# Moving the last join and projection of the attention tail, and handing one residual add and one more tile to GpSimd in each feed-forward round

### What is the reference?

```python
def attn(x):
    xn = x * rsqrt(mean(x * x) + EPS) * norm_w
    q, k, v = xn @ w_q, xn @ w_k, xn @ w_v        # q and k times the rotary factor
    p = softmax(where(causal, q @ k.T / sqrt(16), -inf))
    return x + (p @ v) @ w_o

def ffn(x):
    x_scale = maximum(abs(x).max() / 127.0, 1e-5)  # over all 8 x 1024 x 256 values
    x_int8 = clip(round(x / x_scale), -128, 127)
    return (x_int8 @ weight_int8.T) * x_scale * weight_scale.T + bias

x = layernorm(x + attn(x))
x = layernorm(x + ffn(x))
```

### Which lines change?

In the tail, VectorE makes the join of the next-to-last group (`sT` times `denom_inv`) before it works on the last output tile instead of after it. TensorE runs the first projection job between the two sets of transposes instead of behind both, and turns ten identity tiles (results unused) around the last products with the values. In the feed-forward rounds, GpSimd adds the residual of pair 2 in rounds 0 to 6, where VectorE did, and normalises two tiles of the round before (6 and 7) instead of one (7); ScalarE normalises six instead of seven. GpSimd does these two things at its step i == 3. A new semaphore, `z_added`, counts its adds, and `wait_added` picks the count that stands for a finished pair.

```diff
--- before.py
+++ after.py
@@ -404,6 +404,7 @@
         y_last = sem("y_last")
         o_last = sem("o_last")
         o_pool = sem("o_pool")
+        z_added = sem("z_added")
 
         block = ctx.enter_context(nc.Block())
 
@@ -426,6 +427,13 @@
                 eng.wait_ge(first_k_out, 16)
             else:
                 eng.wait_ge(parts_out, 16 * count - 16)
+
+        def wait_added(eng, g, i):
+
+            if g < NB - 1 and i == 2:
+                eng.wait_ge(z_added, g + 1)
+            else:
+                eng.wait_ge(z_done, 3 * g + ((1, 2, 0, 3)[i] if g < NB - 1 else i + 1))
 
         def wait_read(eng, kind, i, b):
 
@@ -537,7 +545,7 @@
 
                 g, i = divmod(k, 4)
                 if g:
-                    sp.wait_ge(z_done, k - 3)
+                    wait_added(sp, g - 1, i)
                 sp.dma_start(y_bias[:, i], sums[g, :, i]).then_inc(sum_in[i], 16)
 
             def load_max(u, b):
@@ -626,9 +634,9 @@
             every_batch(sp, batch)
 
             def store_half(g, half):
-                sp.wait_ge(o_done, g * 7 + (4 if half == 0 else 6 if g == NB - 1 else 7))
+                sp.wait_ge(o_done, g * 6 + (4 if half == 0 else 6))
                 if half:
-                    sp.wait_ge(*((o_last, 2) if g == NB - 1 else (o_pool, g + 1)))
+                    sp.wait_ge(*((o_last, 2) if g == NB - 1 else (o_pool, 2 * g + 2)))
                 tiles = slice(4 * half, 4 * half + 4)
                 sp.dma_start(out[g].rearrange("(t p) d -> p t d", p=P)[:, tiles], z[g % 4][:, tiles]).then_inc(z_free[g % 4], 16)
 
@@ -807,21 +815,29 @@
                         job(kind, i, of, par ^ other, None, ring_bank(kind, of, i))
 
             every_batch(pe, batch)
+
+            def turn_identity(times):
+
+                for i in range(times):
+                    pe.transpose(banks_b[3][:, (i % 4) * P:(i % 4 + 1) * P], ident[:, :], ident[:, :])
+
+            pe.wait_ge(bank_read, NB * UNITS * NMB)
+            turn_identity(5)
             for m in values_at(STEPS):
                 times_v(NB - 1, 1, m)
+            turn_identity(5)
 
             b = NB - 1
-            pe.wait_ge(bank_read, NB * UNITS * NMB)
             pe.wait_ge(o_read, NB * 8)
             for t in range(4):
                 last = pe.transpose(banks_a[0][:, t * P:(t + 1) * P], o_sb[:, 1, t * P:(t + 1) * P], ident[:, :])
             last.then_inc(last_full, 1)
+            job("wo", 0, b, 1, None, banks_b[0])
             pe.wait_ge(last_normal, 1)
             for t in range(4):
                 last = pe.transpose(banks_a[1][:, t * P:(t + 1) * P], last_s[:, t], ident[:, :])
             last.then_inc(last_full, 1)
-            for i in (0, 1):
-                job("wo", i, b, 1, None, banks_b[i])
+            job("wo", 1, b, 1, None, banks_b[1])
             pe.wait_ge(last_read, 1)
             pe.wait_ge(half_joined, 1)
             for i in (2, 3):
@@ -1021,7 +1037,7 @@
                     act.wait_ge(fln_chain, g * 3 + 3)
                 if g == NB - 1 and i == 2:
                     act.wait_ge(fln_chain, g * 3 + 6)
-                for t in (2 * i, 2 * i + 1)[:2 if i < 3 else 1]:
+                for t in (2 * i, 2 * i + 1) if i < 3 else ():
                     act.activation(z[g % 4][:, t], z[g % 4][:, t], ACT.Identity, scale=z_rstd[g % 2][:, t:t + 1],
                                    bias=z_shift[g % 2][:, t:t + 1]).then_inc(o_done, 1)
 
@@ -1223,6 +1239,8 @@
 
             every_batch(dve, batch)
             b = NB - 1
+            dve.wait_ge(s_in, b * 128 + 96)
+            dve.tensor_tensor(sT[:, 1, 0:CHUNK], sT[:, 1, 0:CHUNK], denom_inv[:, :], ALU.mult).then_inc(joined, 1)
             dve.wait_ge(last_full, 1)
             dve.wait_ge(inverse_out, 16 * (b * 4 + 3))
             o = banks_a[0].rearrange("p (t j w) -> p t j w", t=4, w=VW)
@@ -1231,8 +1249,6 @@
             dve.wait_ge(last_inverted, 1)
             dve.tensor_tensor(last_s[:, :, 64:128].rearrange("p t (j d) -> p t j d", d=DH), o[:, :, :, 0:DH],
                               last_inv.unsqueeze(3).broadcast_to([P, 4, NKV, DH]), ALU.mult).then_inc(last_normal, 1)
-            dve.wait_ge(s_in, b * 128 + 96)
-            dve.tensor_tensor(sT[:, 1, 0:CHUNK], sT[:, 1, 0:CHUNK], denom_inv[:, :], ALU.mult).then_inc(joined, 1)
             job("wo", 0, b, 1, banks_b[0])
             job("wo", 1, b, 1, banks_b[1])
             for i in (2, 3):
@@ -1270,18 +1286,19 @@
                     if i:
                         pair_stats(g, i - 1)
                     dve.wait_ge(acc_read, k + 1)
-                    if last:
-                        dve.wait_ge(biased, i + 1)
-                    else:
-                        dve.wait_ge(sum_in[i], 16 * g + 16)
-                    dve.tensor_tensor(pair, pair, y_bias[:, i].rearrange("p (t n) -> p t n", t=2), ALU.add).then_inc(z_done, 1)
+                    if last or i != 2:
+                        if last:
+                            dve.wait_ge(biased, i + 1)
+                        else:
+                            dve.wait_ge(sum_in[i], 16 * g + 16)
+                        dve.tensor_tensor(pair, pair, y_bias[:, i].rearrange("p (t n) -> p t n", t=2), ALU.add).then_inc(z_done, 1)
                     if i:
                         pair_mean_var(g, i - 1)
                 pair_stats(g, 3)
                 pair_mean_var(g, 3)
 
             def pair_stats(g, i):
-                dve.wait_ge(z_done, g * 4 + i + 1)
+                wait_added(dve, g, i)
                 for t in (2 * i, 2 * i + 1):
                     last = dve.bn_stats(stats[:, t], z[g % 4][:, t])
                 last.then_inc(z_stats, 1)
@@ -1460,22 +1477,32 @@
                 for i in range(4):
                     k = g * 4 + i
                     if last:
-                        pool.wait_ge(z_done, k - 3)
+                        wait_added(pool, g - 1, i)
                         add_bias(g, i)
                     if i == 2 and not first:
                         second_norm(g - 1)
-                        pool.wait_ge(fln_chain, (g - 1) * 3 + 3)
-                        t = TILES - 1
-                        pool.tensor_scalar(z[(g - 1) % 4][:, t], z[(g - 1) % 4][:, t], z_rstd[(g - 1) % 2][:, t:t + 1],
-                                           z_shift[(g - 1) % 2][:, t:t + 1], ALU.mult, ALU.add).then_inc(o_pool, 1)
+                    if i == 3 and not first:
+                        last_tiles(g - 1)
+                    if i == 3 and not last:
+                        pool.wait_ge(acc_read, g * 4 + 3)
+                        pool.wait_ge(sum_in[2], 16 * g + 16)
+                        pair = z[g % 4][:, 4:6]
+                        pool.tensor_tensor(pair, pair, y_bias[:, 2].rearrange("p (t n) -> p t n", t=2), ALU.add).then_inc(z_added, 1)
                 if last:
                     for half in range(2):
                         layer_norm(z_mean_var[par], z_rstd[par], z_shift[par], fln_chain, z_mv, g * 4 + 2 * half + 2,
-                                   ((o_done, (g - 1) * 7),), g + half, NB + g + 2 + half, slice(4 * half, 4 * half + 4))
+                                   ((o_done, (g - 1) * 6),), g + half, NB + g + 2 + half, slice(4 * half, 4 * half + 4))
+
+            def last_tiles(g):
+
+                pool.wait_ge(fln_chain, g * 3 + 3)
+                for t in (TILES - 2, TILES - 1):
+                    pool.tensor_scalar(z[g % 4][:, t], z[g % 4][:, t], z_rstd[g % 2][:, t:t + 1], z_shift[g % 2][:, t:t + 1],
+                                       ALU.mult, ALU.add).then_inc(o_pool, 1)
 
             def second_norm(g):
                 layer_norm(z_mean_var[g % 2], z_rstd[g % 2], z_shift[g % 2], fln_chain, z_mv, g * 4 + 4,
-                           ((o_done, (g - 1) * 7),) if g >= 2 else (), g, NB + g + 2)
+                           ((o_done, (g - 1) * 6),) if g >= 2 else (), g, NB + g + 2)
 
             every_batch(pool, ffn)
```

### What does the profiler show before the change?

One profiled execution on the slowest core, in us unless ns is written; L12 is line 12 of the kernel. 1 busy time (PEld: TensorE's weight loads), 2 busy tenths in 40 slices (PEclk: granted clock), 3 DMA queues, 4 the chain that ended last, 5 costly groups with the idle time before them and its releaser, 6 DMA issues.

```text
span 1190.9 us, 23006 instructions
## 1 busy us (share of the span) xinstructions
PE 1099.4 (92%) x7121; PEld 462.7 (39%) x7121; DVE 971.0 (82%) x3104; ACT 882.7 (74%) x2096; POOL 458.0 (38%) x666
## 2 busy tenths in 40 slices
PE   7689999999999999999999999999999999988573
PEld 4124433443344434443344333443344334323342
DVE  5787788888888888887888888888888888852797
ACT  4157778687778877787768877788868776775697
POOL 2013533335333643453433633364344442233245
PEclk8679999999999999999999999999999999999777
DMA  3544143104430343015220433024301432013276
GB/s 111 172 134 161 47 148 110 38 12 131 136 100 20 107 150 106 24 41 172 94 71 12 130 127 109 21 78 161 110 29 28 156 123 81 12 63 110 59 228 208
DMA packets 80217, 116.94 MB, mean 98 GB/s; under 512 B 21344, under 2 KB 38496, under 8 KB 80096
## 3 DMA queue, kind: packets, MB, share of 16 engines
q1 hardware_dynamic: 78896, 113.38, 30.5%
q10 hardware_dynamic: 1200, 2.10, 0.6%
HBM read 66.18 MB, written 48.48 MB: 96 GB/s over the span
## 4 chain that ended last, share of the span: by engine, by line
PE 69%; issue 8%; ACT 8%; DVE 6%; POOL 4%; DMA 2%; SPq 1%; ACTq 0%; POOLq 0%; DVEq 0%
PE ps_o L755 20%; PE ps_t L737 19%; PE ps_m L723 17%; PE ps_m L708 4%; ACT prob L933 4%; PE ps_m L691 4%; PE ps_m L686 3%; DVE masked L1113 2%; DMA qst<-max_rows 1%; ACT junk L880 1%; PE ps_m L680 1%; POOL z_rstd L1376 1%; SPq L550 1%; DVE maxes L1117 1%; DVE kst L1168 1%
## 5 line engine op out<-in xcount | busy, mean ns | idle before, releaser
L933 ACT ACTIVATE prob<-ps_t 128x512 f32<-128x512 f32 (+3 forms) x1536 | 672.4, 499 | 230.6 <-PE ps_t L737 227.7
L1113 DVE CUSTOM_DVE_ANT_0 masked<-ps_m,causal 128x128 bf16<-128x128 f32 (+3 forms) x1024 | 443.5, 485 | 63.3 <-PE ps_m L723 59.0
L737 PE MATMUL ps_t<-qst,kst 99*128 99x512 bf16 (+3 forms) x1536 | 477.4, 330 | 14.9 <-ACT prob L933 7.5
L723 PE MATMUL ps_m<-kst,qst 96*128 96x512 bf16 (+3 forms) x1536 | 449.3, 335 | 12.0 <-DMA qst<-scratch 10.5
L1117 DVE TENSOR_REDUCE maxes<-ps_m 128x1 f32<-128x512 f32 x512 | 329.3, 684 | 61.3 <-PE ps_m L723 58.7
L1409 POOL TENSOR_SCALAR_AFFINE_SELECT prob<-prob 128x512 f32<-128x512 f32 x256 | 162.9, 636 | 483.7 <-ACT prob L933 483.5
L755 PE MATMUL ps_o<-prob,vst 128*32 128x512 f32 (+3 forms) x3072 | 315.2, 497 | 4.6 <-ACT o_sb L943 2.5
L737 PEld LDWEIGHTS ps_t<-qst,kst 99*128 99x128 bf16 x1536 | 147.6, 97 | 246.3 <-ACT prob L933 162.1
L723 PEld LDWEIGHTS ps_m<-kst,qst 96*128 96x128 bf16 x1536 | 144.1, 99 | 247.2 <-DVE maxes L1113 78.5
L755 PEld LDWEIGHTS ps_o<-prob,vst 128*32 128x32 f32 x3072 | 68.1, 108 | 102.5 <-issue 64.5
L1113 DVE DVE_READ_ACCUMULATOR2_ANT maxes<- 128x1 f32 x1024 | 84.9, 83 | 0.0
(11 more groups left out here) (116 smaller groups left out, 765.3 us busy)
## 6 DMA issues: line engine op xcount, KB each, us to landing
qst<-scratch SPq DMA_DIRECT2D x192, 128.0 KB, 2.9
outputs<-o_sb SPq DMA_DIRECT2D x63, 256.0 KB, 3.1
scratch<-parts SPq DMA_DIRECT2D x15, 768.0 KB, 4.2
sT<-outputs SPq DMA_DIRECT2D x31, 256.0 KB
denom_inv<-inverses SPq DMA_DIRECT2D x31, 256.0 KB
rows<-in_L_attn_x_dram SPq DMA_DIRECT2D x7, 1024.0 KB, 8.6
sums<-xn SPq DMA_DIRECT2D x28, 256.0 KB, 2.4
qkv<-sums SPq DMA_DIRECT2D x28, 256.0 KB, 3.5
```

What stands on the lines that cost most here:

```text
L723: last = pe.matmul(ring[:, n * length:(n + 1) * length], qst[u // 2][0:KROWS, NKV * (u % 2) + j, qt * P:(qt + 1) * P], kst[par][0:KROWS, j ...
L737: pe.matmul(ps_t[:, i % RING, q0:CHUNK], kst[par][:, head, kt * P:(kt + 1) * P], qst[u // 2][:, NKV * (u % 2) + head, c * CHUNK + q0:(c + ...
L933: act.activation(prob[:, n % PROBS, head, q0:CHUNK], ps_t[:, i % RING, q0:CHUNK], ACT.Exp, scale=DH ** -0.5).then_inc(exped, 1)
L1113: last = dve.tensor_tensor_reduce(masked[:, i % 2, m * length:(m + 1) * length], view[:, m, :], causal[:, CHUNK - length:CHUNK], 1.0, NEG, ...
```

### How long did it take before?

| | us |
|---|---|
| Median of 3 runs | 1188.89 (1188.86 to 1195.01) |
| The profiled execution: its own time | 1193.63 |
| The profiled execution: its span | 1190.9 |
| TensorE busy in the span | 1099.4 (92%) |
| VectorE busy | 971.0 (82%) |
| ScalarE busy | 882.7 (74%) |
| GpSimd busy | 458.0 (38%) |

### What was predicted before the run?

The projection was taken to bound the tail, full VectorE and ScalarE the feed-forward rounds. Tail -1.5, round 0 -0.6, six rounds +0.6 and the end +0.2 gave -1.3 us, so 1187.6 us, range 1184.8 to 1190.6.

### Faster or slower?

New time over old: 0.9967, so close to no change.

Over 20 runs the changed kernel took 1191.86 us in the median (1183.72 to 1195.5) and the kernel before 1195.48 us (1188.86 to 1200.98). The ratio is 0.9967, with a 95% interval of 0.9951 to 0.9983: 0.33% faster, 2.0 to 5.9 us on 1195. The three runs of before that stood ahead of the prediction (1188.89) were from the low end of its scatter.

The account below looks back on a forecast made before the run.

Parts of the forecast that it names:

- the ring through GpSimd: Feed-forward rounds: VectorE waits for GpSimd's norm, two tiles, add and gaps, until 6.04 us; six rounds lose 0.1 us each.
- a second tile: GpSimd in feed-forward rounds: first tile ends 3.63 us after the norm's start, a second at 4.60.
- One add of 0.67 us off VectorE: Feed-forward rounds: the change takes one 0.67 us add from VectorE, but the gain is swallowed by GpSimd's ring.
- The tail: Last output tile of attention: the projection bounds; filled hole and clock together counted as 1.5 us sooner.
- -2.3 us if the clock stays at 1.00: Tail case: identity transposes keep TensorE's full clock; chain from 1093.7 ends at 1101.2 instead of 1103.46.
- -0.45 if it falls: Tail case: TensorE's clock falls as before, only the 0.8 us hole is filled; tail ends 0.45 us sooner.
- The 6.9: Tail projection: its 8.08 us would take some 6.9 at full clock, as about 2.4 ran at 0.50.
- the added identity transposes: Tail, TensorE: they may keep the granted clock at 1.00, adding 0.6 us of transposes to the 6.9 us chain.
- held by VectorE's join: Tail: the projection, starting at 1095.38, was held until then by VectorE's join, which ended at 1095.02.
- round 0: First feed-forward round: no norm before it, so it keeps a gain of about 0.6 us.
- three bias adds behind GpSimd's later finish: Last feed-forward round: bias adds queued on GpSimd lose about 0.2 us at the end.
- The danger named for the other side: Seven feed-forward rounds: GpSimd's add and VectorE's traffic stretch by nearly a microsecond each, giving about 1195 us; slower 0.04.

### Why was the prediction wrong?

The forecast was -1.3 us, "within 0.5%", likeliest time 1187.6 us with 1184.8 to 1190.6. The kernel became 0.33% faster (0.17 to 0.49%, 2.0 to 5.9 us), and one trace of each kernel puts the change at -4.8 us. "Within 0.5%" was right, the direction too; the size was about a third of what came. The median, 1191.86 us, also lay above the range, because I had set the forecast on three runs of before at 1188.89, and over 20 runs before stands at 1195.48.

**The gain has two causes of about the same size:** one is that VectorE, which paces the feed-forward rounds, has one residual add less in each of seven of them (a round takes 8.04 us instead of 8.44, 2.0 us over five rounds), the other that the projection in the tail of attention starts earlier and runs at full clock (2.5 us). With the feed-forward part alone the five rounds took 40.2 us against 42.2; with the tail part alone the tail took 16.6 us against 19.1 and the rounds stayed at 8.44. In total time neither part alone could be told from no change (ratios 0.9987, 0.9966 to 1.0008, and 0.9998, 0.9974 to 1.0021), so the split rests on the traces.

**The step that failed: the ring through GpSimd.** The prediction said that the gain of the rounds would be swallowed, since VectorE must wait for GpSimd's norm, two tiles and the add: the add was to end 6.04 us after the norm began, later than the 5.95 at which VectorE took that pair's statistics before. It forecast +0.5 us over five rounds; they brought -2.0. The ring exists, its size was wrong. I priced a second tile at the 0.97 us that the one tile of before took, and added two gaps of 0.09. Two tiles took 1.47 us together, 0.47 less than priced, and the add began 0.04 us ahead of the second tile's end in the record, 0.22 less than the two gaps. The add ended at 5.38, and VectorE came for it at 5.53. With a third tile on GpSimd the add ended at 5.93, VectorE stood 0.34 us waiting for it, and the round was 8.48 us: 0.15 us of room at most is all that the change as made has.

**Why the price was wrong:** 0.97 us is what a tile took that started during an add of VectorE, and not what a tile takes by itself. In the eight traces the 54 tiles that started while VectorE's add ran took 0.93 to 0.99 us, the 44 others 0.55 to 0.57, whatever their place: with one tile on GpSimd and VectorE late, the lone tile took 0.57 us; with two tiles and VectorE's add beside the second, they took 0.55 and 0.97. The second tile of the change starts after VectorE's add has ended, so it costs 0.55. The Trainium skill, "GPSIMD Engine Reference", section 2.1 "Instruction dispatch", says that the completion of a Pool instruction gates what waits on its semaphore but does not hold back the next Pool instruction. The trace agrees as far as that the next one follows without a gap: the second tile's record starts 0.01 us and the add's 0.04 us before the one ahead ends; this is no part of the 0.4 us between the two prices.

**A smaller error hid in the same term.** One add of 0.67 us off VectorE was counted as if VectorE would be 0.67 us shorter. It became 0.41 shorter. The step from the add's start to the next instruction's was 0.59, and it covered 0.18 us in which the aggregation waits for the statistics ahead of it.

**The tail: right mechanism, wrong weight.** The prediction gave -2.3 us if the clock stays at 1.00 and -0.45 if it falls, and counted -1.5. It came to -2.5, with the clock at 1.00 throughout. From the end of the first transposes to the end of the projection TensorE took 9.79 us before and 7.34 after; 0.80 of the 2.45 is the hole that was filled. The remaining 1.65 goes with the clock: the four transposes after the hole take 0.44 us of TensorE's time instead of 0.91, the projection 6.90 instead of 8.08 (overlaps taken off). The 6.9 was forecast well, though the clock's rows of before show about 2.0 us of the projection at 0.50 and not the 2.4 that it was worked out from. What the prediction had wrong here is the reason: it hung the clock on the added identity transposes. Without them one profile still showed 1.00 and a tail of 16.62 us. What the traces point to is the order, in which the first projection job follows the first transposes at once: up to there TensorE was busy 0.43 and 0.24 to 0.26 of two microseconds in both orders, then 0.36 in the old one, whose clock fell to 0.50 within that microsecond, and 1.00 in the new one, whose clock did not. With the tail of before and only the feed-forward part changed the busy shares were 0.42, 0.23 and 0.40, and the clock fell in the microsecond after. All six traces with the new order (five of them with the identity transposes) kept 1.00 there and have tails of 16.55 to 16.62 us, both with the old order lost it and have 19.06 and 19.42. The prediction also had the projection held by VectorE's join. In the trace of before the join ended at 1095.02, while TensorE was in its second transposes until 1095.59, so these held it; the join mattered because the first projection job can't be moved ahead of them without it. The Trainium skill, "TensorE: Matmul & The Clock Gate", Part 1, says that the default state is throttled and that activity releases the throttle. The trace agrees as far as that the clock fell to 0.50 in the thin stretch and was back at 1.00 while the projection ran.

**ScalarE's tile is the helper, not the cause.** With the tiles moved and all adds on VectorE, rounds were 8.44 us, as before. With the add moved and the tile left on ScalarE they were 8.03 to 8.04 for three rounds, then 8.62 and 8.08, in all 40.81 us against 40.20 with both. So the tile is worth 0.6 us over these rounds, and only once the add is gone. (The whole feed-forward part took 78.11 us against 77.26, but 0.20 of that lies in round 0, where ScalarE normalises nothing, and so belongs to the scatter.) Before, ScalarE's own round was 8.54 us (1151.12 to 1159.66, quantisation to quantisation) beside VectorE's 8.44, and it lived on its lead.

**What came near the forecast:** round 0, with no norm before it, was 0.58 us shorter (0.6 forecast). This is in part luck: in the three traces with all adds on VectorE round 0 took 12.58 to 12.78 us and in the five others 12.16 to 12.40, 0.4 us less in the mean, which is what the other rounds gained. From the sixth norm to the end it was 0.30 us longer (0.2 forecast for three bias adds behind GpSimd's later finish). They did start later, 5.36 us after the norm instead of 3.59, and GpSimd's last norm came 0.40 us later behind VectorE's last aggregation. But that is not all of it: VectorE had 0.61 us less to do there, and the end behind the last norm took 0.51 us more, for a reason that stays open. With the tiles moved and all adds on VectorE this last stretch took 25.09 us, 0.53 more than before: VectorE's adds beside the bias adds took 1.39 and 1.53 us there, and 0.85 and 1.53 before. With the tail at -2.50 and the rounds at -2.00 the sum is -4.78. The danger named for the other side, both adds stretching by nearly a microsecond beside each other, didn't come in the rounds, because the two adds never ran at the same time there: beside GpSimd's add (1.27 us) VectorE had its statistics, aggregations and products, which kept their times (a product 0.72 us, as before). Where the adds do meet, they stretch: beside the bias adds of the last round VectorE's adds took 0.97 and 1.16 us instead of 0.67 (0.85 and 1.53 before), and the second of GpSimd's three 1.71 instead of 1.27. So the danger was real and the change missed it by its place in the round, which the prediction hadn't worked out.

**What stays open:** that the clock holds without the identity transposes rests on one profile, and no run shows whether they guard against a fall in some executions. The order of the join and the place of the first job weren't separated from each other either.

### What carries over to other kernels?

When work moves to another engine, follow the loop that it closes in absolute times from one fixed event, and before you take an instruction's price on GpSimd from a trace, look at what VectorE does beside it (here 0.55 us, but 0.93 to 0.99 for one that starts during an add of VectorE). What leaves a full engine saves the step from its start to the next instruction's, less any wait that it covered (0.59 less 0.18, so 0.41 here), and a second engine that is nearly as full caps the gain as soon as its lead is gone. Where unchanged code scatters by more than the effect, compare stretches between fixed events in the traces.

### What did the runs show of the hardware?

- GpSimd, 128x256 f32 multiply-add with two per-partition operands: 0.55 to 0.57 us (44 records in eight traces), but 0.93 to 0.99 when it started while VectorE ran its 128x512 f32 add (54 records). Behind such a first one, two in a row took 1.47 us and three 2.01. The 128x512 f32 add on GpSimd took 1.27 us with no add of VectorE beside it.
- Where an add of VectorE and one of GpSimd (both 128x512 f32) overlapped, in the last round of each trace, the one that started second took longer: VectorE's 0.85 to 1.53 us instead of 0.67, GpSimd's 1.71 to 1.77 instead of 1.27.
- TensorE's granted clock fell to 0.50 in two traces in which TensorE had last been busy 0.43, 0.26 and 0.36, and 0.42, 0.23 and 0.40, of three microseconds, with no idle time longer than 0.81 us; with 0.43, 0.24 and 1.00 it stayed.
- VectorE's aggregation follows its statistics (two of 128x256 f32, 0.74 us) by 0.84 us when nothing stands between them.
